# Eleven on-chip tables, and pair products of one sample in quarter columns with two stores a block

### Which function is being tuned?

```python
# 26 tables of 1000, 1250, 12500 or 125000 rows x 128; ids (2048, 26); all float32
e = stack([tbl_f[ids[:, f]] for f in range(26)], axis=1)
x = concatenate([r_bottom_output[:, None, :], e], axis=1)      # (2048, 27, 128)
gram = einsum('bfd,bgd->bfg', x, x)
z = gram[:, TRIU_I, TRIU_J]                                    # 351 pair products a sample
h = concatenate([z, r_bottom_output], axis=1)                  # (2048, 479)
h = maximum(h @ W_top1 + b_top1, 0)                            # 512
h = maximum(h @ W_top2 + b_top2, 0)                            # 256
y = h @ W_top3                                                 # (2048, 1)
```

### Which lines change?

Table 1, with 1250 rows, joins the picked tables; it is held as 10 chunks of 125 rows instead of 8, and loaded and split in two pieces. One gather a tile goes. A pair matmul now takes one sample (27 x 27 columns), and the four matmuls of four samples go to four PSUM partition starts (0, 32, 64, 96); a unit holds 16 groups of four samples instead of 8, so a tile has two units instead of four. All 128 partitions are stored, with two stores in place of eight.

```diff
-UQ = 8
+UQ = 16
-PICKED = [18, 0, 5, 7, 11, 13, 14, 15, 23, 25]
+PICKED = [18, 0, 5, 7, 11, 13, 14, 15, 23, 25, 1]
+CHUNKS = [ROWS_OF.get(f, V) // VP for f in PICKED]
+PIECES = [(x, c, min(c + VC, CHUNKS[x])) for x in range(X) for c in range(0, CHUNKS[x], VC)]
-ROWS = [cut(0, [4, 4, 4, 4, 1], FIRST_PICK[0]), cut(0, [4, 4, 4, 4, 2], FIRST_PICK[1])]
-PICKS = [cut(FIRST_PICK[0], [2, 2, 2, 2, 1, 1], NF), cut(FIRST_PICK[1], [2, 2, 2, 1, 1, 1], NF)]
+ROWS = [cut(0, [4, 4, 4, 3, 1], FIRST_PICK[0]), cut(0, [4, 4, 4, 4, 1], FIRST_PICK[1])]
+PICKS = [cut(FIRST_PICK[0], [2, 2, 2, 2, 2, 1], NF), cut(FIRST_PICK[1], [2, 2, 2, 2, 1, 1], NF)]
...
-                for s in range(S):
-                    at = s % 2 * NF
-                    own = slice(s // 2 * 64 + at, s // 2 * 64 + at + NF)
-                    sp.dma_start(scratch_of[s, 0:NF, 0:NF, :], gram_of[own, at:at + NF, :]).then_inc(gram_stored, 16)
-                    sp.dma_start(scratch_of[s, 0:NF, NF:GW, :], gram_of[own, at:at + K, :]).then_inc(gram_stored, 16)
+                sp.dma_start(scratch_of[:, 0:NF, :], gram_of).then_inc(gram_stored, 16)
+                sp.dma_start(scratch_of[:, NF:GW, :], gram_of[:, 0:K, :]).then_inc(gram_stored, 16)
...
-                    pool.wait_ge(unit_done, UNITS * (TB * b - step[0]) + HALF * (step[1] + 1))
+                    pool.wait_ge(unit_done, UNITS * (TB * b - step[0]) + step[1] + 1)
...
-                    for c in range(VC):
+                    for c in range(CHUNKS[x]):
                         for m in range(SPLIT):
...
                 for r in range(UQ):
-                    for h in range(2):
-                        two = feat[t][:, u * UQ + r, 2 * h:2 * h + 2, :]
-                        last = pe.matmul(gram_ps[h * 64:h * 64 + TWO, u % 2, r * TWO:(r + 1) * TWO], two, two,
+                    for s in range(S):
+                        one = feat[t][:, u * UQ + r, s, :]
+                        last = pe.matmul(gram_ps[s * FP:s * FP + NF, u % 2, r * NF:(r + 1) * NF], one, one,
                                          start=(r == 0), stop=True, skip_group_check=True)
...
                     dve.tensor_copy(gram_of[:, :, u * UQ:(u + 1) * UQ],
-                                    gram_ps[:, u % 2, 0:UQ * TWO].rearrange("p (q g) -> p g q", g=TWO))\
+                                    gram_ps[:, u % 2, 0:UQ * NF].rearrange("p (q g) -> p g q", g=NF))\
```

More of the change, by code:

```diff
@@ L11 @@
+import itertools
 from contextlib import ExitStack
@@ L34 @@
 QB = TB * Q
-UQ = 8
+UQ = 16
 UNITS = Q // UQ
-HALF = UNITS // 2
-TWO = 2 * NF
+FP = 32
 K = (NF - 1) // 2
@@ L44 @@
 H1, H2 = 512, 256
+ROWS_OF = {1: 1250}
 V = 1000
@@ L55 @@
 LATE = BLOCKS - 3
-PICKED = [18, 0, 5, 7, 11, 13, 14, 15, 23, 25]
+PICKED = [18, 0, 5, 7, 11, 13, 14, 15, 23, 25, 1]
 X = len(PICKED)
+CHUNKS = [ROWS_OF.get(f, V) // VP for f in PICKED]
+CHUNK_AT = list(itertools.accumulate(CHUNKS, initial=0))
+PIECES = [(x, c, min(c + VC, CHUNKS[x])) for x in range(X) for c in range(0, CHUNKS[x], VC)]
 TABLE_AT = [f for f in range(NTAB) if f not in PICKED] + PICKED
@@ L64 @@
 ORDER = [0] + [f + 1 for f in TABLE_AT]
+KINDS = VC, max(CHUNKS)
 def cut(start, sizes, end):
@@ L93 @@
 FIRST_STEPS = [s for s in STEPS if s[0] in ("pick", "rows") or s[:2] == ("gram", 0)]
-HIGH_AT = {None: (0, 1), ("rows", 0, 0): (2, 3), ("pick", 0): (4, 5), ("pick", 1): (6, 7), ("pick", 2): (8,),
-           ("pick", 3): (9,)}
+HIGH_AT = {None: (0, 1), ("rows", 0, 0): (2, 3), ("pick", 0): (4, 5), ("pick", 1): (6, 7), ("pick", 2): (8, 9),
+           ("pick", 3): (10, 11)}
 IDS = slice(0, 5 * NB), slice(5 * NB, X * NB)
@@ L114 @@
 MLP = 7
-STORES = 2 * S * 16
 GATES = {(0, 0): ("rows", 1, 1), (0, 1): ("rows", 1, 3), (0, 2): ("gram", 1, 0), (0, 3): ("pick", 0),
@@ L149, in sem @@
             return ctx.enter_context(nc.semaphore(name))
-        const = sb("const", [P, P + VC])
+        const = sb("const", [P, P + sum(KINDS)])
         ident = const[:, 0:P]
@@ L159, in tower @@
         b2_sb = sb("b2_sb", [P, H2 // P])
-        parts = sb("parts", [VP, X, SPLIT, VC, D], F32R)
+        parts = sb("parts", [VP, SPLIT, CHUNK_AT[X], D], F32R)
         work = sb("work", [P, 2 * VC * D])
@@ L170, in tower @@
         ids32 = sb("ids32", [P, X * NB], I32)
-        onehot = [sb(f"onehot{h}", [VP, VC, 2 * NB], F32R) for h in range(HOT)]
-        gram = sb("gram", [P, TWO, QB])
-        gram_last = gram[:, :, :].rearrange("p g q -> p (g q)").rearrange("p (t g q) -> p t g q", t=TB, g=TWO)
+        onehot = [sb(f"onehot{h}", [VP, VC * 2 * NB], F32R) for h in range(HOT)]
+        gram = sb("gram", [P, NF, QB])
+        gram_last = gram[:, :, :].rearrange("p g q -> p (g q)").rearrange("p (t g q) -> p t g q", t=TB, g=NF)
         pairs = sb("pairs", [PC, NC, S, QB])
@@ L181, in tower @@
         y = work[0:1, rest + NB:rest + 2 * NB]
-        scratch = nc.dram_tensor("scratch", (BLOCKS - 1, S, NF + 1, GW, QB), F32, kind="Internal").ap()
-        scratch_last = nc.dram_tensor("scratch_last", (TB, S, NF + 1, GW, Q), F32, kind="Internal").ap()
+        scratch = nc.dram_tensor("scratch", (BLOCKS - 1, P, GW, QB), F32, kind="Internal").ap()
+        scratch_last = nc.dram_tensor("scratch_last", (TB, P, GW, Q), F32, kind="Internal").ap()
         turn_ps = ctx.enter_context(nc.psum_tensor("turn_ps", [P, RING, 4, P], F32))
@@ L216, in pair_rows_of, with hot @@
         def pair_rows_of(scratch_of, c, s):
-            flat = scratch_of[s, :, :, :].rearrange("f g q -> (f g) q")
+            flat = scratch_of[s * FP:(s + 1) * FP, :, :].rearrange("f g q -> (f g) q")
             at = FC * c * (GW + 1) + 1
             return flat[at:at + FC * (GW + 1), :].rearrange("(f g) n -> f g n", g=GW + 1)[:, 0:K, :]
+        def hot(g, width):
+            chunks = VC if width == 2 else max(CHUNKS)
+            return onehot[g % HOT][:, 0:chunks * width * NB].rearrange("p (c n) -> p c n", c=chunks)
         def load_last_pairs(eng, loads, loaded):
-            eng.wait_ge(gram_stored, STORES * RUNS)
+            eng.wait_ge(gram_stored, 2 * 16 * RUNS)
             for c, s in loads:
@@ L247, in store_gram @@
                 sp.wait_ge(unit_out, units)
-                for s in range(S):
-                    at = s % 2 * NF
-                    own = slice(s // 2 * 64 + at, s // 2 * 64 + at + NF)
-                    sp.dma_start(scratch_of[s, 0:NF, 0:NF, :], gram_of[own, at:at + NF, :]).then_inc(gram_stored, 16)
-                    sp.dma_start(scratch_of[s, 0:NF, NF:GW, :], gram_of[own, at:at + K, :]).then_inc(gram_stored, 16)
+                sp.dma_start(scratch_of[:, 0:NF, :], gram_of).then_inc(gram_stored, 16)
+                sp.dma_start(scratch_of[:, NF:GW, :], gram_of[:, 0:K, :]).then_inc(gram_stored, 16)
             def load_pairs(run, pairs_of, scratch_of, bottoms, loaded):
-                sp.wait_ge(gram_stored, STORES * (run + 1))
+                sp.wait_ge(gram_stored, 2 * 16 * (run + 1))
                 wait(sp, bot_done, bottoms)
@@ L271, in load_raw @@
                 wait(sp, part_lo, n - 1)
-                rows_of = tables[PICKED[n]].rearrange("(p c) d -> p c d", p=VP)
+                x, c, end = PIECES[n]
+                rows_of = tables[PICKED[x]].rearrange("(p c) d -> p c d", p=VP)
                 for part in RAW_PARTS:
-                    sp.dma_start(raw[part, n % 2, :, :], rows_of[part, :, :]).then_inc(raw_in[n % 2], 16)
+                    sp.dma_start(raw[part, n % 2, 0:end - c, :], rows_of[part, c:end, :]).then_inc(raw_in[n % 2], 16)
             load_tile(0, 0)
@@ L281, in _ @@
             load_tile(0, 1)
-            for n in range(2, X):
+            for n in range(2, len(PIECES)):
                 load_raw(n)
@@ L362, in pick_rows @@
                     if isinstance(b, int) and b == 0:
-                        pe.wait_ge(part_lo, x + 1)
-                    for c in range(VC):
+                        pe.wait_ge(part_lo, len([p for p in PIECES if p[0] <= x]))
+                    for c in range(CHUNKS[x]):
                         for m in range(SPLIT):
-                            last = pe.matmul(turn_ps[:, n % RING, 2 * a:2 * a + 2, :], parts[:, x, m, c, :],
-                                             onehot[g % HOT][:, c, a * NB:(a + 1) * NB],
-                                             start=(c == 0 and m == 0), stop=(c == VC - 1 and m == SPLIT - 1))
+                            last = pe.matmul(turn_ps[:, n % RING, 2 * a:2 * a + 2, :], parts[:, m, CHUNK_AT[x] + c, :],
+                                             hot(g, len(PICKS[late][g]))[:, c, a * NB:(a + 1) * NB],
+                                             start=(c == 0 and m == 0), stop=(c == CHUNKS[x] - 1 and m == SPLIT - 1))
                 last.then_inc(group_done, 1)
@@ L377, in gram_unit @@
                 for r in range(UQ):
-                    for h in range(2):
-                        two = feat[t][:, u * UQ + r, 2 * h:2 * h + 2, :]
```

(36 more changed lines are left out.)

### What did one profiled run look like?

The page is one execution under the profiler, slowest core; times in us unless marked ns, Lnnn a source line. Parts: engine busy times, 40 slices in busy tenths (PEclk is TensorE's granted clock), DMA queues, the critical chain, the costliest instruction groups (busy, mean ns, idle before and its releaser), DMA issues.

```text
span 544.5 us, 10389 instructions
## 1 busy us (share of the span) xinstructions
PE 413.3 (76%) x4026; PEld 365.1 (67%) x4026; DVE 190.8 (35%) x460; ACT 155.8 (29%) x266; POOL 269.9 (50%) x270
## 2 busy tenths in 40 slices
PE   0876759768788787968787786957868687885896
PEld 0776659656687566957587674956768565884775
DVE  3872616142152421715136050432316151350010
ACT  1552304204032040412414132230504105231331
POOL 6875444544256442663635545456435644465201
PEclk9986859879699797988889897996989869998897
DMA  8577122411224112340132401324113411331210
GB/s 221 185 209 244 26 67 90 158 35 34 61 87 149 39 34 62 91 153 29 44 105 60 141 28 51 118 71 131 34 51 109 155 35 40 94 89 40 65 51 13
DMA packets 33695, 47.62 MB, mean 87 GB/s; under 512 B 21644, under 2 KB 24081, under 8 KB 33672
## 3 DMA queue, kind: packets, MB, share of 16 engines
q1 hardware_dynamic: 25142, 30.05, 18.0%
q0 software_dynamic: 8512, 17.25, 11.1%
q10 hardware_dynamic: 18, 0.01, 0.0%
HBM read 38.42 MB, written 8.86 MB: 87 GB/s over the span
## 4 chain that ended last, share of the span: by engine, by line
PE 60%; issue 16%; another core or an unknown queue 8%; ACT 5%; DMA 5%; DVE 3%; SPq 2%; POOL 0%; ACTq 0%; DVEq 0%
PE turn_ps L366 20%; PE gram_ps L381 18%; PE mlp_ps L413 10%; PE turn_ps L352 6%; PE mlp_ps L424 5%; DMA work<-tbl 4%; ACT feat L475 3%; DVE onehot L574 2%; ACT feat L486 2%; DVE parts L592 1%; ACT parts L538 1%; PE mlp_ps L399 1%; SPq L226 1%; POOL rows L324 0%
## 5 line engine op out<-in xcount | busy, mean ns | idle before, releaser
L324 POOL DMA_INDIRECT rows<-tbl,idx x262 | 267.1, 1020 | 240.8 <-issue 64.7
L366 PE MATMUL turn_ps<-onehot,parts 125*128 125x256 f32 x1232 | 167.7, 298 | 23.4 <-issue 8.9
L366 PEld LDWEIGHTS turn_ps<-onehot,parts 125*128 125x128 f32 x1232 | 159.5, 205 | 28.5 <-issue 17.4
L381 PE MATMUL gram_ps<-feat 128*54 128x54 f32 x2048 | 102.2, 255 | 86.4 <-issue 61.6
L574 DVE TENSOR_SCALAR onehot<-ids,const 125x512 fp32r<-125x512 int32 (+1 forms) x384 | 141.2, 442 | 67.0 <-PE turn_ps L366 43.6
L381 PEld LDWEIGHTS gram_ps<-feat 128*54 128x54 f32 x2048 | 86.0, 168 | 108.2 <-issue 99.5
L585 DVE COPY gram<-gram_ps 128x432 f32<-128x432 f32 x64 | 37.7, 606 | 257.8 <-remote 230.0
L475 ACT ACTIVATE feat<-turn_ps 128x512 f32<-128x512 f32 (+2 forms) x80 | 78.6, 1027 | 96.5 <-PE turn_ps L352 90.2
L486 ACT ACTIVATE feat<-turn_ps 128x256 f32<-128x256 f32 (+1 forms) x96 | 45.8, 590 | 165.6 <-PE turn_ps L366 85.6
L352 PE MATMUL turn_ps<-const,rows 128*128 128x128 f32 x278 | 47.7, 303 | 14.1 <-DMA rows<-tbl,idx 14.1
L413 PE MATMUL mlp_ps<-pairs,w1p_sb 117*128 117x256 f32 x168 | 49.2, 461 | 2.1 <-issue 2.1
(11 more groups left out here) (13 smaller groups left out, 39.7 us busy)
## 6 DMA issues: line engine op xcount, KB each, us to landing
ids<-idx_cols SPq DMA_DIRECT2D x16, 640.0 KB
scratch<-gram SPq DMA_DIRECT2D x28, 182.2 KB
work<-tbl SPq DMA_DIRECT2D x10, 448.0 KB
rows<-tbl,idx POOLq DMA_INDIRECT x262
scratch<-gram SPq DMA_DIRECT2D x28, 87.8 KB
pairs<-scratch SPq DMA_DIRECT2D x84, 29.2 KB
rows<-bottom SPq DMA_DIRECT2D x16, 64.0 KB
scratch_last<-gram SPq DMA_DIRECT2D x8, 91.1 KB
```

What stands on the lines that cost most here:

```text
L324: pool.indirect_dma_start(rows[t][:, j, :], None, tables[TABLE_AT[j - 1]], bass.IndirectOffsetOnAxis(ap=idx[t][:, j - 1:j], axis=0)).then_ ...
L366: last = pe.matmul(turn_ps[:, n % RING, 2 * a:2 * a + 2, :], parts[:, x, m, c, :], onehot[g % HOT][:, c, a * NB:(a + 1) * NB], start=(c == ...
L381: last = pe.matmul(gram_ps[h * 64:h * 64 + TWO, u % 2, r * TWO:(r + 1) * TWO], two, two, start=(r == 0), stop=True, skip_group_check=True)
```

### How long did it take before?

| | before |
|---|---|
| median of 3 runs | 544.5 us |
| profiled execution, own time | 546.27 us |
| its span | 544.5 us |
| mean granted TensorE clock | 0.865 |
| TensorE busy, share of span | 413.3 us, 76% |
| VectorE busy | 190.8 us, 35% |
| ScalarE busy | 155.8 us, 29% |
| GpSimd busy | 269.9 us, 50% |

### What was expected?

TensorE was taken to set the end, its pair products short of instructions beside gathers. Terms 38 + 16 + 4 (cutting two more pieces at the start) - 20 - 12 - 2 = +24 us gave 568 us, range 528 to 635.

### Faster or slower?

The kernel now needs 2.6% more time.

The changed kernel takes 563.7 us (median of 10 runs, 554.9 to 567.3) against 544.5 us (median of 10); the ratio is 1.026, interval 1.019 to 1.033. The changed kernel is slower; a second measurement gave 560.6 us and a ratio of 1.035, interval 1.022 to 1.047.

What follows compares the result with a forecast made beforehand.

Steps and rivals of the forecast that it cites:

- Some 50 more records are left once the gathers are done, 1.3 us a half, +38 us in all.: Pair halves beside gathers: with records doubled, some 50 more remain after the gathers, at 27 ns each; +38 us over about 30 halves.
- Instructions arrive too slowly while gathers run.: Pair products on TensorE beside indirect gathers: instruction supply, not columns, sets the pace; 64 records take about 5.2 us.
- The other side: Pair halves: stall follows gathers alone, narrow products overlap, each half loses about 1 us; 525 us; faster by over 2%: 0.22.
- Twenty more pick matmuls a block, +16 us.: Picks on TensorE: eleventh table adds 20 matmuls a block for 2 transposes, +2 us a block, +16 us.
- late rows and slack: One gather a tile less: late rows give back perhaps 20 us; slack there swallows about 12 us of added TensorE time.
- Six stores fewer at the end, 2 us.: End of the kernel: six stores fewer give 2 us.
- the deductions: Amounts subtracted in the sum: 20 us for late rows, 12 for slack, 2 for fewer stores.

### Why was the prediction right, and where its sum was not?

The main cause of the 563.7 us in place of 544.5: the pair products run beside indirect gathers, and beside them about the same number of records gets through, wide or narrow. In the traces 56 of the 64 records of a half (median) had started before its last gather ended on GpSimd, and after the change 58 of 128. So 70 records were left in place of 8, and a half ended 2.0 us after that gather in place of 1.5: the narrow products could not shorten it. The picks behind these stages also took longer, at a lower granted clock. With the new products alone, without the eleventh table, the kernel took 560.6 us where the kernel before, measured with it, took 524.4. With eight small stores in place of the two large ones it took 568.9, 1.048 of the kernel before measured with it, so the stores are not the loss. With two groups of gathers put behind the second half of the pair products the changed kernel took 511.4 us, where without that it took 556.9 (its code moved, measured together), and the second half of tile 0 fell from 5.06 to 1.55 us.

- **"Some 50 more records are left once the gathers are done, 1.3 us a half, +38 us in all."** The count was right: 62 more. The price of a half was too high. The records that are left take 16 ns each (69 in 1.08 us) and not 27, and the wide products, too, ran on for 1.5 us after the last gather; the medians differ by 0.5 us a half, an estimate of 15 us over 30 halves. The sums of all pair stages, from first record to last, say 162.5 and 155.7 us in two traces of the kernel before, 175.8 with the new products alone, and 170.7 with the whole change and its code moved. In the measured times the new products cost 36 us where the kernel before took 524.4; no trace of it at that time exists, so the full price of the products is not settled.
- **"Instructions arrive too slowly while gathers run."** As a count this holds: 56 records of a half got through before, 58 after the change and 66 with the new products alone. What passes from the gathers to TensorE is still open: of 870 pick matmuls of 256 columns beside gathers in the kernel before, only 7 start more than 0.4 us after the one ahead.
- **The other side, "the stall follows the gathers alone, four narrow products run side by side, each half loses 1 us, 525 us".** They do run side by side, at 10.4 ns a record in a quiet stretch. But no time is gained beside the gathers: the second halves of tile 0 take 5.06 us in the changed kernel and 5.88 with the new products alone, before 4.91. Its 525 us is not the sum of its terms either; 30 us less for the halves and the other terms give 500.
- **Missing: the clock.** The granted clock of the pair stages of tile 1 was 0.66 on the mean of seven blocks with the new products alone, and 0.79 and 0.76 in the two traces of before. In one block it was 0.63 instead of 0.86, and the 32 pick matmuls behind the stage took 5.8 us at 0.63 instead of 4.0 at 1.00; TensorE had been busy 6.5 of 12.7 us ahead of them, before 7.3 of 12.5. That the lower busy time brings the clock down is read from the rows and was not tried by itself. From the first pair products of block 1 to those of the last tile the trace of the new products alone takes 476.0 us, that of before 457.4. Of these 18.6 us more, each group counted with the wait ahead of it, the picks have 13.1 and the pair stages 6.9, and the rest gives 1.4 back. Against the second trace of before (461.2 us) the picks have 12.5 and the pair stages 20.2, and the rest gives 18 back, so only the share of the picks is the same in both.
- **"Twenty more pick matmuls a block, +16 us."** Not seen in the time: with 18 of them left out it was 556.4 us where it was 556.9, no difference beyond the spread of the runs. In four of seven blocks a pair half behind the picks then waited 2.3 to 2.8 us longer for its gathers, and the granted clock was lower, 0.80 for 0.84. The prediction took off 32 us for late rows and slack, more than this term; no run shows these two apart, so that they covered it is luck. All together the eleventh table gained about 4 us (560.6 to 556.9, measured together) once the code was moved.
- **Missing: the program's length.** The first loop's code is fetched again in each pass, 52 instruction packets in place of 16, with waits of 3.40, 2.66 and 1.76 us at the head of a pass; 29 idle matmuls ahead of the loops brought the packets to 25 and ended these waits. The time was then 556.9 us, and 560.6 and 563.7 without them at other times; as gathers go on during the waits, that the fetching costs time in all is not shown. A packet holds 16 KB (0.26 MB in 16). The Trainium skill, "Runtime: NRT & Kernel Launch", section on instruction fetch, gives blocks of 16 KiB and says that a taken branch whose target is not at hand stalls for the fetch; the waits at the head of a pass agree. It calls the cost of crossing a block boundary mostly hidden; the last tile's products, outside the loops and without gathers, stop for 2.24 us at 542.2 us, where an instruction packet had started at 541.7, and there the trace differs.
- **"Six stores fewer at the end, 2 us."** About right: the end, from the last pair products on, went from 24.1 to 22.7 us.

So the direction was right, and the step that it rests on, records left over after the gathers, is in the traces. That 568 us came so near to 563.7 is in part luck: 38 us and the 16 us of the picks were too much by the traces, the picks' loss to the clock was missing, and the deductions are not shown. With the later gates the kernel before took 520.5 us, 0.956 of what it took with the old gates beside it, and the changed kernel 511.4, 0.978 of the kernel before beside it; whether the change gains once the gathers are out of the way is not settled.

### What carries over to other kernels?

When a stage shows a burst, a trickle and a burst, look at what ends the trickle before changing the work: here the gathers ended it, and moving two groups of gathers by half a stage took 45 us off the changed kernel (556.9 to 511.4) and 29 off the kernel before (549.9 to 520.5), while products of half the width cost time. Count what gets through beside the gathers in instructions and not in columns. Some 20 us of pick matmuls cut from TensorE gave 0.5 us, so price a cut by the wait behind it and not by its busy time. Look at the instruction queue after a change that makes a loop's body longer, and at the granted clock behind a stage in which TensorE waits.

### What was not expected of the hardware?

Beside gathers about the same number of pair instructions got through, 56 of 64 wide ones and 58 of 128 narrow ones, with a rhythm of about 0.73 us between small groups of 1 to 6 records. Moving a loop by 116 instructions, with nothing else changed in it, ended the fetching of its code in each pass (52 packets to 25). In quiet code outside the loops TensorE stood still for 2.24 us once 201 records had run at 10.4 ns each, beside a single instruction packet; with the code moved this came after 143 records.
